# Expert outputs of a token-routed layer: scattered tile by tile, or stored in slot order and fetched by token

### What is the reference?

```python
x = x + L0_conv(_ln_c(x))              # linear attention, projection, bias
t = tokens(x)
t = t + L0_ffn(_ln_t(t))               # 8 experts, top 2 of 8, weights by softmax
x = x_of(t)
x = x + L1_conv(_ln_c(x))              # 3x3 convolution in 8 groups, plus bias
t = tokens(x)
t = t + L1_ffn(_ln_t(t))               # 8 experts, top 1

# L0_ffn, for each expert e (128 -> 512 -> 128)
h = silu(xt @ W1[e]) @ W2[e]
out = out + cw[:, e:e + 1] * h         # cw is zero but for the token's two experts
```

### What does the change do?

Layer 0's scatter is gone. SyncE stores each `y` tile as one contiguous block into the DRAM tensor `by_slot`. When all 71 are stored, GpSimd issues 64 indirect gathers (2 halves x 16 token tiles x 2 choices), each of 128 rows of 512 bytes, with the slot numbers in `pos_i` as indices. VectorE now adds both choices. The convolution's bias moves from a GpSimd addition over `X` into ScalarE's copy of the convolution out of PSUM. The padding of the convolution's input is cleared before the fetches. Layer 1's `mixture` keeps its scatter into the output.

```diff
-        returned = nc.dram_tensor("returned", [SLOTS[0] * TOK, P], F32).ap()
+        by_slot = nc.dram_tensor("by_slot", [NTILE[0] * P, P], F32).ap()
...
+            def wait_back(self, eng):
+                if not isinstance(self.i, int) or self.i > 0:
+                    eng.wait_ge((stored, row_back)[self.l][self.u], 16 * self.i)
...
+        def wait_outputs(eng, l):
+            for u in range(UNROLL):
+                eng.wait_ge((stored, row_back)[l][u], 16 * uses(l, u))
...
-            wait_returned(0)
-            for s in range(HALVES):
-                for g in range(4):
-                    for k, loaded in enumerate((y_loaded, y2_loaded)):
-                        v = tokens(returned[k * TOK:(k + 1) * TOK, :])
-                        sp.dma_start(ws[:, (YA, YB)[k] + s, 4 * g:4 * g + 4, :], v[s, :, 4 * g:4 * g + 4, :]).then_inc(loaded[s][g], 16)
+            def store_outputs():
+                def step(part, t):
+                    t.wait(sp, ym_ready)
+                    sp.dma_start(by_slot[bass.ds(t.j * P, P), :], y[t.u][:, :]).then_inc(stored[t.u], 16)
+                schedule(sp, 0, {"store": 0}, step)
...
+            store_outputs()
             load_experts(1, W1b, W2b)
...
+            def fetch_choices(s, g):
+                for t in range(4 * g, 4 * g + 4):
+                    for k, loaded in enumerate((y_loaded, y2_loaded)):
+                        pool.indirect_dma_start(
+                            out=ws[:, (YA, YB)[k] + s, t, :], out_offset=None, in_=by_slot,
+                            in_offset=bass.IndirectOffsetOnAxis(ap=pos_i[:, 0, k, NT * s + t:NT * s + t + 1], axis=0)).then_inc(loaded[s][g], 16)
...
-                schedule(pool, l, {"gather": GATHERED, "scatter": 0}, step)
+                schedule(pool, l, {"gather": GATHERED, "scatter": 0} if l else {"gather": GATHERED}, step)
...
             mixture(0)
+            pool.wait_ge(exp_tab_ready, 1)
             clear_padding()
+            wait_outputs(pool, 0)
             for s in range(HALVES):
-                add_first_choices(s)
-            for s in range(HALVES):
-                add_bias(s, convb_bc, "conv")
+                for g in range(4):
+                    fetch_choices(s, g)
...
-                act.activation(ws[:, CO, 4 * b:4 * b + 4, :], p_conv[b][:, :].rearrange("p (t c) -> p t c", t=4), ACT.Copy).then_inc(co_ready, 1)
+                act.activation(ws[:, CO, 4 * b:4 * b + 4, :], p_conv[b][:, :].rearrange("p (t c) -> p t c", t=4), ACT.Identity,
+                               bias=convb_col[:, 0:1]).then_inc(co_ready, 1)
...
-                schedule(v, l, {"y": 0, "wt": 2, "src": GATHERED + 1, "to": 1}, step)
-            def add_second_choices(s, g):
-                v.wait_ge(y2_loaded[s][g], 16)
-                v.wait_ge(first_added, 4 * s + g + 1)
+                parts = {"y": 0, "wt": 2, "src": GATHERED + 1}
+                schedule(v, l, {**parts, "to": 1} if l else parts, step)
+            def add_choices(s, g):
                 xs = X[:, s, 4 * g:4 * g + 4, :]
+                v.wait_ge(y_loaded[s][g], 4 * 16)
+                then(v.tensor_tensor(xs, xs, ws[:, YA + s, 4 * g:4 * g + 4, :], ALU.add))
+                v.wait_ge(y2_loaded[s][g], 4 * 16)
                 v.tensor_tensor(xs, xs, ws[:, YB + s, 4 * g:4 * g + 4, :], ALU.add).then_inc(y_added, 1)
```

More of the change, by code:

```diff
@@ L88, in program @@
         rows = [nc.dram_tensor(f"rows{l}", [TOK, ROWS[l]], F32).ap() for l in range(2)]
-        returned = nc.dram_tensor("returned", [SLOTS[0] * TOK, P], F32).ap()
-        results = returned, out.rearrange("b h w c -> (b h w) c")
+        by_slot = nc.dram_tensor("by_slot", [NTILE[0] * P, P], F32).ap()
+        result = out.rearrange("b h w c -> (b h w) c")
         X = sb("X", [P, HALVES, NT, P])
@@ L122, in program @@
         bout_bc = sb("bout_bc", [P, P])
-        convb_bc = sb("convb_bc", [P, P])
+        convb_col = sb("convb_col", [P, 1])
         bs_bc = sb("bs_bc", [P, E])
@@ L223, in program @@
         y2_loaded = [[sem(f"y2_loaded{s}_{g}") for g in range(4)] for s in range(HALVES)]
-        first_added, y_added = sem("first_added"), sem("y_added")
+        y_added = sem("y_added")
         conv_done, co_ready = sem("conv_done"), sem("co_ready")
@@ L227, in program @@
         xg_loaded = [sem(f"xg_loaded{u}") for u in range(UNROLL)]
+        stored = [sem(f"stored{u}") for u in range(UNROLL)]
         row_back = [sem(f"row_back{u}") for u in range(UNROLL)]
@@ L394, in _ @@
             sp.dma_start(b2_f[:, :], b2).then_inc(small_loaded, 16)
-            sp.dma_start(convb_bc[:, :], row(conv_b, P)).then_inc(small_loaded, 16)
+            sp.dma_start(convb_col[:, :], conv_b.rearrange("(c a) -> c a", a=1)).then_inc(small_loaded, 16)
             sp.dma_start(bs_bc[:, :], row(bs, E)).then_inc(small_loaded, 16)
@@ L418, in store_rows @@
                     sp.dma_start(tokens(rows[l][:, 0:ROW])[s], xd[:, s * NT:(s + 1) * NT, :]).then_inc(rows_stored, 16)
-            def wait_returned(l):
-                for u in range(UNROLL):
-                    sp.wait_ge(row_back[u], 16 * sum(uses(i, u) for i in range(l + 1)))
-            store_rows(0)
-            wait_returned(0)
-            for s in range(HALVES):
-                for g in range(4):
-                    for k, loaded in enumerate((y_loaded, y2_loaded)):
-                        v = tokens(returned[k * TOK:(k + 1) * TOK, :])
-                        sp.dma_start(ws[:, (YA, YB)[k] + s, 4 * g:4 * g + 4, :], v[s, :, 4 * g:4 * g + 4, :]).then_inc(loaded[s][g], 16)
+            def store_outputs():
[3 more added lines that the diff above has]
+                schedule(sp, 0, {"store": 0}, step)
+            store_rows(0)
+            store_outputs()
             load_experts(1, W1b, W2b)
@@ L435, in _ @@
             store_rows(1)
-            wait_returned(1)
+            wait_outputs(sp, 1)
         @block.gpsimd
@@ L508, in step @@
                         t.wait(pool, ym_ready)
-                        t.wait(pool, to_ready)
+                        t.wait(pool, to_ready, first(1))
                         pool.sem_inc(held[2], 1)
                         pool.indirect_dma_start(
-                            out=results[l], out_offset=bass.IndirectOffsetOnAxis(ap=to[t.u][:, 0:1], axis=0),
+                            out=result, out_offset=bass.IndirectOffsetOnAxis(ap=to[t.u][:, 0:1], axis=0),
                             in_=y[t.u][:, :], in_offset=None,
-                            bounds_check=SLOTS[l] * TOK - 1, oob_is_err=False).then_inc(row_back[t.u], 16)
+                            bounds_check=TOK - 1, oob_is_err=False).then_inc(row_back[t.u], 16)
                 pool.wait_ge(rows_stored, 16 * HALVES * (1, 3)[l])
-                schedule(pool, l, {"gather": GATHERED, "scatter": 0}, step)
+                schedule(pool, l, {"gather": GATHERED, "scatter": 0} if l else {"gather": GATHERED}, step)
             pool.wait_ge(small_loaded, 16 * N_SMALL)
@@ L1333, in step @@
                         t.wait(v, wt_ready)
-                        t.wait_round(v, row_back, 1)
+                        t.wait_back(v)
                         if l == 0:
@@ L1371, in add_convolved @@
             def add_convolved(s, b):
-                if b == 0:
-                    v.wait_ge(biased, HALVES + s + 1)
                 wait_turned(v, "CO", s, b)
@@ L1385, in _ @@
             v.wait_ge(padding, 4)
-            add_second_choices(0, 0)
-            add_second_choices(0, 1)
+            add_choices(0, 0)
+            add_choices(0, 1)
             normalise("conv0", 0, 1e-6)
-            add_second_choices(0, 2)
+            add_choices(0, 2)
             pad(0, 0)
             pad(0, 1)
-            add_second_choices(0, 3)
+            add_choices(0, 3)
             normalise("conv1", 0, 1e-6)
@@ L1396, in _ @@
             for i in range(2):
-                add_second_choices(1, 2 * i)
-                add_second_choices(1, 2 * i + 1)
+                add_choices(1, 2 * i)
+                add_choices(1, 2 * i + 1)
                 normalise(f"conv{i}", 1, 1e-6)
```

### What does the profiler show before the change?

One profiled execution on the slowest core, in us unless ns is written; L12 is line 12 of the kernel. 1 busy time (PEld: TensorE's weight loads), 2 busy tenths in 40 slices (PEclk: granted clock), 3 DMA queues, 4 the chain that ended last, 5 costly groups with the idle time before them and its releaser, 6 DMA issues.

```text
span 569.8 us, 11164 instructions
## 1 busy us (share of the span) xinstructions
PE 445.3 (78%) x2935; PEld 373.5 (66%) x2936; DVE 236.8 (42%) x939; ACT 283.0 (50%) x706; POOL 277.4 (49%) x274
## 2 busy tenths in 40 slices
PE   3499999455888888888888814999994388889985
PEld 2257669454877777777767713677784377777774
DVE  6977356886122222222222228544238322232221
ACT  3375655942545454545445412221618167666762
POOL 2630000065577777777767645330001257777763
PEclk9789899655799999999999965999997579999998
DMA  6900000030111111111111249400303822222220
GB/s 186 292 0 2 0 1 2 1 150 5 44 53 48 50 50 52 47 49 47 49 46 48 42 135 341 118 0 1 74 1 78 146 76 72 78 70 64 80 71 5
DMA packets 38699, 38.06 MB, mean 67 GB/s; under 512 B 6283, under 2 KB 31389, under 8 KB 38416
## 3 DMA queue, kind: packets, MB, share of 16 engines
q1 hardware_dynamic: 31008, 21.55, 13.3%
q0 software_dynamic: 7664, 16.19, 10.3%
HBM read 25.06 MB, written 13.57 MB: 68 GB/s over the span
## 4 chain that ended last, share of the span: by engine, by line
PE 57%; issue 12%; DVE 12%; DMA 11%; POOL 4%; ACT 2%; POOLq 1%; SPq 1%; DVEq 0%; ACTq 0%
PE bank L709 16%; PE bank L701 13%; PE bank L673 10%; DMA xg<-rows,src 7%; PE bank L553 4%; PE bank L597 3%; PE bank L565 3%; PE bank L693 2%; DMA rows<-xd 2%; DVE stats L1054 2%; PE bank L610 1%; DMA ws<-returned 1%; POOL xpad_lo L495 1%; POOL result L511 1%; PE bank L582 1%
## 5 line engine op out<-in xcount | busy, mean ns | idle before, releaser
L709 PE MATMUL bank<-w,hidden 128*128 x880 | 126.6, 287 | 23.0 <-issue 19.3
L709 PEld LDWEIGHTS bank<-w,hidden 128*128 128x128 f32 x880 | 106.9, 191 | 39.1 <-issue 36.4
L504 POOL DMA_INDIRECT xg<-rows,src x110 | 107.2, 975 | 47.5 <-issue 13.5
L701 PE MATMUL bank<-xgT,hidden 128*128 128x128 f32 x880 | 121.4, 282 | 0.4 <-ACT hidden L951 0.3
L701 PEld LDWEIGHTS bank<-xgT,hidden 128*128 128x128 f32 x880 | 110.3, 197 | 2.3 <-issue 1.4
L495 POOL TENSOR_TENSOR xpad_lo<-xpad_lo,signed_id 128x576 fp32r<-128x576 f32 (+1 forms) x12 | 20.3, 1692 | 141.7 <-DVE xpad_lo L1180 141.7
L511 POOL DMA_INDIRECT returned<-y,to x71 | 71.9, 1012 | 29.4 <-issue 19.4
L941 ACT ACTIVATE hidden<-bank 128x512 f32<-128x512 f32 x71 | 42.4, 597 | 87.4 <-PE bank L701 87.4
L1336 DVE TENSOR_SCALAR y<-bank,wt 128x128 f32<-128x128 f32 x71 | 24.9, 351 | 142.9 <-PE bank L709 142.9
L951 ACT ACTIVATE hidden<-w 128x512 f32 x110 | 70.2, 638 | 2.5 <-issue 1.5
L936 ACT ACTIVATE hidden<-bank,b_cols 128x128 f32<-128x128 f32 x156 | 44.4, 368 | 31.6 <-PE bank L701 31.6
(11 more groups left out here) (166 smaller groups left out, 636.9 us busy)
## 6 DMA issues: line engine op xcount, KB each, us to landing
w<-in_L_ffn_W SPq DMA_DIRECT2D x16, 512.0 KB, 6.4
rows<-xd SPq DMA_DIRECT2D x4, 1040.0 KB, 6.8
ws<-returned SPq DMA_DIRECT2D x16, 256.0 KB, 7.2
X<-in_x SPq DMA_DIRECT2D x8, 256.0 KB, 5.5
rows<-X SPq DMA_DIRECT2D x2, 1024.0 KB, 7.6
xg<-rows,src POOLq DMA_INDIRECT x110
returned<-y,to POOLq DMA_INDIRECT x71, 2.3
result<-y,to POOLq DMA_INDIRECT x39, 2.3
```

The source lines that it names most:

```text
L504: pool.indirect_dma_start(out=xg[t.u][:, 0:ROWS[l]], out_offset=None, in_=rows[l], in_offset=bass.IndirectOffsetOnAxis(ap=src[t.u][:, 0:1] ...
L701: ins = pe.matmul(to_, w1_tile[t.r][:, k * P:(k + 1) * P], xgT[t.r][:, :], start=True, stop=True)
L709: ins = pe.matmul(p_y[t.r][:, 0:P], hT[t.r][:, k * P:(k + 1) * P], weights(w2, t, k), start=(k == 0 and not l), stop=(k == FC - 1))
```

### What were the times without the change?

| | before |
|---|---|
| median of 3 runs | 575.18 us (574.37 to 579.0) |
| profiled execution, first to last instruction | 569.8 us |
| TensorE busy (matmul) | 445.3 us, 78% |
| VectorE busy | 236.8 us, 42% |
| ScalarE busy | 283.0 us, 50% |
| GpSimd busy | 277.4 us, 49% |
| layer 0: gathers / scatters on GpSimd | 110 gathers in both layers, 107.2 us / 71 scatters, 71.9 us |
| TensorE's granted clock, mean (1.0 is full) | 0.900 |

### Faster or slower?

Slower: a run takes 0.85% more time than it did.

The changed kernel takes 581.02 us (median of 6 runs, 579.24 to 583.43) against 575.5 us before (median of 6 runs). The ratio is 1.0085, 95% interval 1.0055 to 1.0114: slower by a little under 1%.

What follows compares the result with a forecast made beforehand. GpSimd was taken to bound layer 0's expert loop, with TensorE the limit after the change. Loop -34 us, longer path to the convolution +25, lower clock +3: about -6 us, so 570 us, range 557 to 587.

Steps and rivals of the forecast that it cites:

- GpSimd limited the expert loop: Layer 0's expert loop: without the scatter TensorE limits, 2.1 us per tile instead of 2.58, 34 us less.
- The slow case: Layer 0's expert loop: TensorE's register loads cause its 0.4 us gaps; period 2.4 us, 13 us saved, 589 us total.
- The fetches would cost GpSimd 80 us: Behind layer 0's expert loop: 64 fetches through GpSimd's queue at 1.24 to 1.25 us each, 80 us in all.
- The path after the last output: Last expert output to half 1's first convolution: near 90 us instead of 66, giving back 24 to 25 us.
- the give-back: The longer way from last expert output to half 1's convolution, set against the loop's saving: 24 to 25 us.
- The 90 us of the same step: Last expert output to half 1's convolution: store about 2.6 us, fetches 80, landing 2, additions through turning about 5.
- the 5 us that I allowed: Between the last fetch's landing and half 1's convolution: additions, statistics, normalising and turning, about 5 us.
- A lower clock: Convolution after the fetches: a TensorE that has idled may run at a lower clock, adding 2 to 4 us.
- The end of the program: After layer 1's last output: the prediction had no term for this stretch.

### Why was the prediction wrong?

I predicted 570 us, 6 us faster, and measured 581, 5.5 us slower (ratio 1.0085, 1.0055 to 1.0114). The main cause of the outcome is that 64 indirect fetches, issued one after the other by GpSimd at 1.25 us each, stand between layer 0's expert loop and the convolution and take back all that the loop gains: the last expert output comes 36 us earlier, and half 1's first convolution starts no earlier. With 32 of the 64 fetches left out that convolution started 34.2 us earlier. With all fetches replaced by 16 contiguous loads of the same tensor, the tokens not put back in order, the kernel took 536.6 us, 44 us less than the changed one. The slowdown that is left lies at the program's end: from layer 1's last output to the end of the span it takes 11.6 us instead of 6.6, and GpSimd's closing DRAIN is what ends last there.

| start, us | before, two traces | changed, two traces |
|---|---|---|
| last expert output of layer 0 | 330.03, 329.08 | 293.95, 293.72 |
| first convolution of half 1 | 385.43, 387.29 | 387.20, 386.28 |
| from the one to the other | 55.4, 58.2 | 93.3, 92.6 |
| last output of layer 1 | 563.13, 568.25 | 566.57, 569.35 |
| from there to the end of the span | 6.6, 6.6 | 11.6, 11.6 |

In the means of these traces the last output comes 35.7 us earlier, the path behind it is 36.1 us longer, the stage up to layer 1's last output 1.9 and the end 5.0 us longer: 7.2 us between the spans, where the medians of all runs differ by 5.5.

The forecast's steps, one by one:

- GpSimd limited the expert loop, with a gather and a scatter per tile, and TensorE would go at 2.1 us per tile without the scatter, 34 us less. This held. From the first to the last down projection (147.15 and about 292.8 us, 70 intervals) the period was 2.08 us against 2.58, and the last output came 35.1 to 36.3 us earlier, of which up to 1 us was there before the loop began. The slow case, in which TensorE's own register loads keep the period at 2.4 us, did not occur.
- The fetches would cost GpSimd 80 us. They took 80.3 us, from 296.76 to 377.1. The row of one such DMA, 0.94 us, is GpSimd's time alone; the profile's median from issue to landing is 2.5 us, and as the next one starts after 1.25 us, the transfers overlap. The Trainium skill, "Perfetto Trace Analysis", section "Summary: the profiler window per engine type", says that the row of a DMA issued from GpSimd ends when its descriptors are generated and hides the data movement; the row's 0.94 us beside 2.5 us to landing agree with it.
- The path after the last output would lengthen from 66 to 90 us, which gives back 24 to 25 us. This step failed, and it is the term that was mis-sized: the give-back is 34 to 38 us. The row at 395.65 us in the trace of the kernel before, which I took for half 1's first convolution, is its second. The first, in the same timeline, starts at 385.43 us, 55.4 us after the last output; each convolution of 27 matmuls is three rows of nine, and I took one by its place beside a transposition without counting the eight of them. That alone is 10 us, and it turns a forecast of 6 us faster into one of 4 us slower.
- The 90 us of the same step came out as 93. The chain from the landing of the last fetch to the convolution was longer than the 5 us that I allowed: 8.5 us, from the last addition at 378.71 to 387.20. ScalarE runs its program in order, and four copies of half 0's convolutions, of about 0.7 us each, had been queued behind the normalisation that waited for the last fetch; three of them stand ahead of the padding that half 1 needs and held it up by about 1.7 us. Where the other 1.8 us beyond the allowance went was not followed up.
- A lower clock would cost 2 to 4 us. TensorE was busy 36.8 of 81 us during the fetches, at a mean granted clock of 0.66. It then idled for 5.7 us ahead of half 1, whose first nine matmuls took 3.92 us at a granted clock of 0.57, near the lower level of 1.2 GHz, instead of 2.58 us at 1.00. By the second convolution the loss is 1.3 us (11.55 us between the two starts against 10.22), and 1.7 us in the changed kernel's other trace. The term was there and smaller than forecast.
- The end of the program was not in the sum. From layer 1's last output to the end of the span it takes 11.6 us instead of 6.6, in both traces of either kernel; this term, put at nothing, is nearly the whole measured slowdown. The same stretch took 11.2 us with 32 fetches and 6.1 with contiguous loads in their place; the closing DRAIN was 10.35 us with 64 fetches, 9.94 with 32 and 4.79 with none. One more DRAIN placed behind the fetches, where GpSimd had no other work, brought it to 7.64 us, the stretch to 8.9 and the median from 582.2 to 579.0 us. So the fetches lengthen the end; what GpSimd does in that time, and why half the fetches cost nearly as much there as all, is not shown.

Between half 1's convolution and layer 1's last output the changed kernel's two traces are 2 us later in the mean, but the two traces of the kernel before differ by 3.3 us there and those of the changed one by 3.7; nothing is concluded from that.

### What carries over to other kernels?

Work that is moved off an engine in a loop counts as saved only if it does not come back in a row behind the loop: a scatter that overlapped with matmuls cost 0.5 us per tile net, while its replacement cost 1.25 us per fetch in a place where the next stage could not start without it. When a stage's new start is compared with the old one, identify the same instruction in the old trace by counting from the start of the stage; the neighbouring row of the same shape was 10 us off here, more than the whole forecast. Look at what other engines have queued behind the wait that becomes longer: they run in order, and what they had to do earlier then lands on the path.

The Trainium skill, "DMA: Bandwidth & Descriptors", section "Issuing engine by pattern", gives indirect patterns to GpSimd and simple loads to SyncE. The runs show what that division means here: GpSimd issued 64 fetches at 1.25 us each, 80.3 us, where SyncE's 16 contiguous loads let half 1's convolution start 50.9 us after the last output.

### What had not been expected of the hardware

- The end of GpSimd's program is longer where the 64 or 32 fetches were issued, and not by the number of indirect DMAs. From layer 1's last output to the end of the span it took 6.6 us in both traces of the kernel before (220 indirect DMAs on GpSimd, no fetch), 6.1 us with 149 and no fetch, 11.2 us with 181 (32 fetches) and 11.6 us in both traces with 213 (64 fetches). The closing DRAIN itself took 2.907, 4.79, 9.94 and 10.35 us and repeats to the nanosecond or nearly so for the same kernel; the 2.907 stands behind an idle time of 3.00 us that the other three do not have.
- An indirect DMA of 128 rows holds GpSimd for 0.94 us and 0.30 us more before the next, whether its index comes from a tile copied in a loop (gathers of layer 0, rows of 520 bytes, 0.94 us) or from a column of a larger table (fetches, rows of 512 bytes, 0.94 us). Loads of layer 1's weights, which SyncE issued from 294.7 to 305.7 us, did not change that pace: the fetches from 296.76 us on started 1.25 us apart.
